# Attention slots: where the sums' matmuls and the first attend stand in TensorE's order

### What is the reference?

```python
Q = jnp.einsum('btd,hkd->bthk', x, W_Q) + b_Q
K = jnp.einsum('btd,hkd->bthk', x, W_K) + b_K
V = jnp.einsum('btd,hkd->bthk', x, W_V) + b_V
scores = jnp.einsum('bqhk,bshk->bhqs', Q, K) / jnp.sqrt(d_head)
attn = jax.nn.softmax(scores, axis=-1)
out_h = jnp.einsum('bhqs,bshk->bqhk', attn, V)
return jnp.einsum('bqhk,hdk->bqd', out_h, W_O) + b_O
```

### What was edited?

The sums' matmuls move in the second period from the front of the second scores to behind the second maximum tile. The attend of unit 0, which alone stood at the end of the second period, moves to the end of the third, where it goes ahead of units 1 and 2.

```diff
-        ATTENDS = ((-3, -2, -1), (0,), (1, 2), (3, 4), (5, 6))
+        ATTENDS = ((-3, -2, -1), (), (0, 1, 2), (3, 4), (5, 6))
...
                     if p < 4 and S + 2 < SLOTS:
                         project(p // 2, S + 2, p % 2)
-                    if small_use(S, p):
+                    if small_use(S, p) and p != 1:
                         small_fill(small_use(S, p))
...
                     if p == 4 and S + 1 < SLOTS and not early:
                         max_row(S + 1)
+                    if p == 1 and small_use(S, p):
+                        small_fill(small_use(S, p))
                     for u in ATTENDS[p]:
                         if 10 * S + u >= 0:
                             attend(10 * S + u)
```

### Where does the old version spend its time?

The page is one execution under the profiler, slowest core; times in us unless marked ns, Lnnn a source line. Parts: engine busy times, 40 slices in busy tenths (PEclk is TensorE's granted clock), DMA queues, the critical chain, the costliest instruction groups (busy, mean ns, idle before and its releaser), DMA issues.

```text
span 1939.9 us, 38842 instructions
## 1 busy us (share of the span) xinstructions
PE 1755.0 (90%) x14819; PEld 1020.3 (53%) x14819; DVE 1295.2 (67%) x2015; ACT 1147.3 (59%) x1806; POOL 1096.3 (57%) x770
## 2 busy tenths in 40 slices
PE   8798899999999999999999999999999879893079
PEld 7685444554555455455545544554555346562068
DVE  3986555567556655765665576567556559798976
ACT  1454666566656766666676667566656636697700
POOL 2034677667767776766776677667767710274100
PEclk9899999999999999999999999999999989997589
DMA  8240001000100100010001001000100100145623
GB/s 327 101 163 28 15 29 33 18 16 15 43 20 17 43 15 16 22 42 16 15 29 36 15 15 47 17 15 16 42 20 17 42 21 0 54 183 206 217 79 127
DMA packets 73076, 106.52 MB, mean 55 GB/s; under 512 B 26032, under 2 KB 47792, under 8 KB 72912
## 3 DMA queue, kind: packets, MB, share of 16 engines
q1 hardware_dynamic: 63280, 86.08, 13.4%
q10 hardware_dynamic: 7136, 9.44, 1.4%
q0 software_dynamic: 2496, 8.80, 1.3%
HBM read 72.17 MB, written 31.78 MB: 54 GB/s over the span
## 4 chain that ended last, share of the span: by engine, by line
PE 69%; DVE 14%; ACT 10%; issue 4%; DMA 2%; POOL 1%; ACTq 0%; DVEq 0%; SPq 0%; POOLq 0%
PE ps L616 16%; PE ps L630 14%; PE ps L572 11%; PE ps L650 6%; ACT probs L928 6%; PE ps L659 5%; PE ps L837 4%; PE ps L863 4%; PE ps L593 4%; DVE G L1594 2%; PE ps L641 2%; DVE umax L1597 2%; DMA wo_raw<-wo_t 2%; DVE nmax L1312 1%; PE ps L528 1%
## 5 line engine op out<-in xcount | busy, mean ns | idle before, releaser
L928 ACT ACTIVATE probs<-ps,sc 128x640 f32<-128x640 f32 x640 | 507.7, 793 | 474.2 <-PE ps L616 468.7
L1312 DVE TENSOR_REDUCE nmax<-ps 128x2 f32<-128x640 f32 x640 | 525.9, 822 | 343.7 <-PE ps L593 337.6
L474 POOL TENSOR_TENSOR psum_p<-psum_p,probs 128x640 f32<-128x640 f32 x384 | 615.0, 1602 | 230.3 <-ACT probs L928 212.3
L630 PE MATMUL ps<-probs,v_part 128*64 128x320 f32 x2560 | 415.2, 445 | 0.0
L474 POOL TENSOR_TENSOR psum_p<-probs 128x640 f32<-128x640 f32 x128 | 202.6, 1583 | 179.7 <-ACT probs L928 179.6
L630 PEld LDWEIGHTS ps<-probs,v_part 128*64 128x64 f32 x2560 | 155.2, 136 | 160.7 <-issue 76.8
L593 PE MATMUL ps<-KH,QH 64*128 64x320 f16 x1280 | 193.5, 298 | 17.4 <-DVE nmax L1312 16.6
L616 PE MATMUL ps<-QH,KL 64*128 64x320 f16 x1280 | 191.8, 296 | 0.0
L616 PE MATMUL ps<-QH,dk_hi 64*128 64x320 f16 x1024 | 158.7, 307 | 27.8 <-ACT probs L928 23.5
L616 PEld LDWEIGHTS ps<-QH,dk_hi 64*128 64x128 f16 x1024 | 49.2, 92 | 230.5 <-ACT probs L928 144.0
L616 PE MATMUL ps<-QL,dk_hi 64*128 64x320 f16 x1024 | 153.3, 296 | 0.0
(11 more groups left out here) (239 smaller groups left out, 3347.7 us busy)
## 6 DMA issues: line engine op xcount, KB each, us to landing
inv_all<-inv_scratch SPq DMA_DIRECT2D x126, 160.0 KB, 3.1
xbuf<-x_t SPq DMA_DIRECT2D x32, 512.0 KB, 3.5
u_scratch<-ubuf SPq DMA_DIRECT2D x48, 320.0 KB, 2.2
uin<-u_scratch SPq DMA_DIRECT2D x30, 512.0 KB, 3.8
h_scratch<-h_all POOLq DMA_DIRECT2D x8, 640.0 KB, 3.9
h<-h_scratch SPq DMA_DIRECT2D x8, 640.0 KB, 4.4
h_scratch<-h SPq DMA_DIRECT2D x8, 640.0 KB, 4.3
hin<-h_scratch SPq DMA_DIRECT2D x10, 512.0 KB, 5.1
```

Source lines behind the costliest of these rows:

```text
L474: pool.tensor_tensor(dst, src, probs[:, N % RING, :, :], ALU.add).then_inc(sum_done, 1)
L630: last = mm(av[64 * h:64 * h + 64, :], v_part[S // 2 % 2][:, j, c:c + 64], probs[:, N % RING, h, :], start=j == 0, stop=j == TT - 1)
L928: fn(probs[:, N % RING, :, :], score, ACT.Exp, scale=S_SCORE).then_inc(prob_ready, 1)
L1312: v.tensor_reduce(nmax[:, S % 2, 2 * t:2 * t + 2, half], peak, op=ALU.max, axis=AX.X, negate=True).then_inc(top_free, 1)
```

### How fast was the old version?

| | before |
|---|---|
| median of 3 runs | 1943.04 us (1941.95 to 1944.0) |
| the profiled execution | 1941.74 us |
| its span | 1939.9 us |
| TensorE busy (matmuls) | 1755.0 us, 90% |
| VectorE, ScalarE, GpSimd busy | 67%, 59%, 57% |
| TensorE's share of the chain that ended last | 69% |
| mean granted TensorE clock | 0.967 |

### What did the forecast say?

TensorE was taken as busiest in attention, but bound in each slot's second period by a ScalarE and VectorE chain. 62 x 0.54 = 33 us, less about 2: 1943 + 31 = 1974 us, range 1958 to 1983.

### What happened to the run time?

Run time went up by 1.8%.

The changed kernel takes 1975.69 us (median of 5 runs, 1972.6 to 1980.19) against 1942.93 us of the kernel before (5 runs, 1941.95 to 1944.0). The ratio is 1.0175, with a 95% interval of 1.0163 to 1.0187: slower, by 32.8 us or 1.75%, where 1974 was forecast.

A forecast was written before the change was run, and what follows sets the result against it.

The forecast's parts named there:

- The second period keeps its length: Second period: the ScalarE and VectorE chain holds the third period's first maximum matmul at 1050.14; the change does not move it.
- Nothing in the chain waits for the sums: Second period: the chain from exponentials and QH to QL and maximum reduction waits for neither the sums nor an attend.
- ScalarE's wait of 0.40 us goes and nothing is gained: Second period: ScalarE's 0.40 us wait before its exponentials goes, but the earlier start becomes a wait at the maximum matmul.
- The third period pays 0.54 us for the attend: Third period's second half: the moved attend costs 0.54 us, paid in full; 62 slots make 33 us.
- A few slots give back some 2 us: Third period: a few slots in which ScalarE is late give back about 2 us.
- The other side: Maximum's bank free early: 0.40 us kept, fifth period's 0.16 us wait gone, about -0.02 us a slot, 1942 us; faster 0.05.

### Why the prediction came out near the measured time

The main cause of the loss of 32.8 us is that one attend (0.54 us of TensorE's time, the products of one unit's probabilities with V) left, in each slot, the end of the second period, where TensorE has to wait anyway, and went to the third, where it doesn't. With the attend's move alone the kernel took 1975.37 us, as much as with the whole change (1975.69); with the sums' move alone it took 1943.45, within 0.2% of the kernel before (1941.89 in those runs).

- *The second period keeps its length.* The prediction said that the third period's first maximum matmul waits until VectorE has freed the bank of the maximum tile, and that this comes at the end of a chain that the change does not touch: exponentials and QH on ScalarE, then QL and the reduction of the tile on VectorE (QH and QL are the high and low parts of Q; the reduction gives the row maxima). The matmul stood 4.18 us after the period's first scores in the kernel before, in the changed one, and with either half of the change alone. When VectorE made the reduction ahead of QL, the changed kernel fell from 1975.69 to 1952.15 us and the wait of 0.39 us at that matmul was gone. So the chain is the cause there, and not just a neighbour. In the kernel before it is one of two causes: with the bank freed early there, the second exponentials still held the matmul at 4.14 us.
- *Nothing in the chain waits for the sums.* This holds for the order in which VectorE works, but the tile that it reduces last is made behind the sums on TensorE, and is there only while QL is being made. With the reduction ahead of QL in the kernel before, VectorE waited 1.42 us for that tile, and the kernel took 16.1 us longer.
- *ScalarE's wait of 0.40 us goes and nothing is gained.* Both happened: the exponentials follow QH without a gap, and where the attend stood TensorE now waits 0.24 us ahead of the scores and 0.39 us ahead of the maximum matmul.
- *The third period pays 0.54 us for the attend.* From the third period's first K projection to the fourth period's scores it was 4.24 us before and 4.78 after. Over 62 slots that is 33.5 us, and 32.8 were measured. Summed over all these slots the stretch took 33.4 us more in the profiled executions.
- *A few slots give back some 2 us.* This step missed. The prediction gave no row for it, and the traces show nothing given back: outside the stretch that grew by 33.4 us the 62 slots kept their time within 0.1 us. Without this term the sum is 1943 + 33 = 1976, closer to the measured 1975.69 than the forecast of 1974.
- *The other side:* the forecast's rival wanted the bank free early, which would keep the 0.40 us, and a wait of 0.16 us in front of the fifth period's scores gone, to end at 1942 us. With the bank freed early the K projection did come 0.42 us sooner, but the other wait stayed: in the kernel before it stands in 33 of the 64 slots, from 0.16 us up and 9.4 us in all, and it is the same in the changed kernel, with or without the exchange. So 0.54 - 0.42 = 0.12 us a slot are left, and the kernel was still 0.53% slower than before (1952.15 us).

The Trainium skill, "Perfetto Trace Analysis", section "Matmuls", advises that independent matmul groups rotate through PSUM banks, so that the evacuation of one overlaps the next group's matmuls. The trace of the changed kernel agrees on what a single buffer does: the maximum tile has one, and its next matmul waited 0.39 us in the slot shown for VectorE's reduction. A second buffer was not tried.

### What carries over to other kernels?

Work that fills a wait in a busy engine's order is free where it stands, and costs its full time wherever the engine does not wait; so before moving it, ask what ends last in the stretch that it leaves. To shorten that stretch, every chain that ends there must become shorter: here the exponentials and the bank of the maximum tile ended within 0.1 us of each other, and lifting one alone was worth nothing. A change in one engine's order can turn the best order of another engine round, as the exchange on VectorE did (23.5 us less with the change, 16.1 us more without it).

### What was not expected of the hardware?

In the changed kernel VectorE's o_lo and GpSimd's KL (the low parts of the attention output and of K) each take longer. In the kernel before, o_lo takes 1136 ns on average and KL 1337; the profile after has these two rows (busy us, mean ns, then the idle time before them):

```profile
L1347 DVE SCALAR_TENSOR_TENSOR o_lo<-o_norm,b_scaled,o_hi 128x640 f16<-128x640 f32 x64 | 110.5, 1726 | 7.5 <-ACT o_hi L972 7.5
...
L438 POOL TENSOR_TENSOR KL<-dk,dk_hi 128x512 f16<-128x512 f32 x64 | 109.1, 1705 | 4.8 <-ACT dk_hi L945 4.8
```

The timelines of VectorE and GpSimd in one slot of the changed kernel show an overlap:

```profile
1048.77 1.86 DVE L1347 SCALAR_TENSOR_TENSOR o_lo<-o_norm,b_scaled,o_hi 128x640 f16<-128x640 f32 x1
```

```profile
1046.73 3.22 POOL L474 TENSOR_TENSOR psum_p<-psum_p,probs 128x640 f32<-128x640 f32 x2 [0.19 <-ACT probs L930]
1049.90 1.75 POOL L438 TENSOR_TENSOR KL<-dk,dk_hi 128x512 f16<-128x512 f32 x1
```

o_lo starts at 1048.77, while a sum on GpSimd runs until 1049.95, and ends 0.7 us after that; KL, which starts there, takes 1.75 us. In the kernel before, o_lo took 0.88 us in the same slot. The Trainium skill, "SBUF — State Buffer", sections "Who interferes with whom" and "Summary: rules for kernel authors", says that a VectorE instruction with two SBUF inputs contends with a GpSimd instruction that reads SBUF, and that the second to issue blocks until the first is done. These starts and ends agree roughly: 0.7 us from the end of the sum to the end of o_lo, where an undisturbed one takes 0.88. It is the sums' move that brings this about: with that alone o_lo took 1897 ns on average, with the attend's move alone 1136. It cost no time that the runs show, as the kernel with the sums' move alone took 1943.45 us. When VectorE makes its reduction ahead of QL in the changed kernel, o_lo is back at 1167 ns; by the same run, that is not where the 23.5 us came from.

The runs of the changed kernel spread over 7.6 us, from 1972.6 us at a mean granted clock of 0.970 to 1980.19 at 0.966; the kernel with the attend's move alone goes from 1972.96 at 0.970 to 1980.96 at 0.966. The 13 runs of the kernel before go from 1940.23 at 0.968 to 1944.04 at 0.966, so a step of the clock goes with about as much time there. The kernel with the sums' move alone does not fit in: 1941.78 us at 0.970 and 1944.2 at 0.967. Why is not known.
